# Last two batches of three attention passes: packed steps, and chunk scaling shared with GpSimd

### What does this kernel compute?

```python
feat = (h @ W).reshape(n, 4, 64)
e = leaky_relu(el[src] + er[dst], 0.2)        # one score per edge and head
emax = segment_max(e, dst)
ex = exp(e - emax[dst])
denom = segment_sum(ex, dst)
rst = segment_sum(ex / denom[dst] * feat[src], dst)
```

### What was edited?

Only batches 24 (`SPLIT`) and 25 (`LAST`) of a pass are treated differently. Of their chunks VectorE scales number 8, GpSimd seven (1, 3, 5, 7, 10, 12, 14) and ScalarE the eight others. In iteration 23 the mid steps of batch 24 stand in chunks 2 to 6 instead of 4 to 13, with `find` after chunk 5 instead of 11. The new steps of batch 25 leave iteration 23; in iteration 24 all steps of batch 25 stand between chunk 8 and the end.

```diff
-    BY_DVE = (4, 8, 12)
-    BY_ACT = tuple(k for k in range(CB) if k not in BY_DVE)
+    LAST, SPLIT = NBT - 1, NBT - 2
+    def by_dve(b):
+        return (8,) if b >= SPLIT else (4, 8, 12)
+    def by_pool(b):
+        return (1, 3, 5, 7, 10, 12, 14) if b >= SPLIT else ()
+    def by_act(b):
+        return tuple(k for k in range(CB) if k not in by_dve(b) + by_pool(b))
...
+            for b in range(SPLIT, NBT):
+                gp.wait_ge(exps, b + 1)
+                for k in by_pool(b):
+                    rows = rows_of(b, k).rearrange("p (h c) -> p h c", h=HEADS)
+                    gp.tensor_tensor(rows[:, :, 0:HC], rows[:, :, 0:HC], rows[:, :, HC:HW].broadcast_to([P, HEADS, HC]), ALU.mult).then_inc(scaled_last, 1)
...
-                old, mid, new = b >= 0, 0 <= b + 1 < NBT, b + 2 < NBT
+                old, mid, new = b >= 0, 0 <= b + 1 < NBT, b + 2 < LAST
...
-                        if k in (0, 4, 8):
+                        if b >= SPLIT:
+                            if k == 4:
+                                scale(b, 8)
+                        elif k in (0, 4, 8):
                             scale(b, k + 4)
                         add(b, k, windows)
+                    if b == SPLIT - 1:                 # VectorE
+                        make_hot(b * CB + k + RING)
+                        if k == 2: local_largest(SPLIT); grow(SPLIT)
+                        if k == 3: spread_back(SPLIT); with_there(SPLIT); leak(SPLIT); first_part(SPLIT)
+                        if k == 4: first_rest(SPLIT); second_part(SPLIT); third_part(SPLIT)
+                        if k == 5: carried(SPLIT); carried_leak(SPLIT); fall(SPLIT); fall_at_most(SPLIT)
+                        if k == 6: weigh(SPLIT); weigh_leak(SPLIT); below(SPLIT); below_at_most(SPLIT)
+                        continue
+                    if b == SPLIT:                     # VectorE
+                        make_hot(b * CB + k + RING)
+                        if k == 9: rising(LAST)
+                        if k == 11: top(LAST)
+                        if k == 13: local_largest(LAST); grow(LAST); ... ; second_part(LAST); third_part(LAST)
+                        if k == 14: carried(LAST); carried_leak(LAST); fall(LAST); fall_at_most(LAST)
+                        if k == CB - 1: weigh(LAST); weigh_leak(LAST); below(LAST); below_at_most(LAST)
+                        continue
...
+                    if b == SPLIT:                     # PE, after total(b, k)
+                        if k == 8: turn_terms(LAST)
+                        if k == 10: turn_back(LAST)
+                        if k == 12:
+                            for q in range(4): local_maxima(LAST, q)
+                        if k == CB - 1: find(LAST)
+                        continue
...
-                    if mid and k == 11:
+                    if mid and k == (5 if b == SPLIT - 1 else 11):
                         find(b + 1)
```

More of the change, by code:

```diff
@@ L2067, in attention_over_edges, with up_to @@
     PARTS = 3
-    BY_DVE = (4, 8, 12)
-    BY_ACT = tuple(k for k in range(CB) if k not in BY_DVE)
+    LAST, SPLIT = NBT - 1, NBT - 2
[5 more added lines that the diff above has]
+        return tuple(k for k in range(CB) if k not in by_dve(b) + by_pool(b))
+    def up_to(share, b, k):
+        return sum(len(share(before)) for before in range(b)) + share(b).index(k) + 1
     QUARTER = CB // 4
@@ L2095, in attention_over_edges @@
             st.sem(n) for n in ("index_in", "turn", "hot_in", "turned_in", "upto_in", "back_in", "tops_in", "maxima_in", "parts_in", "found_in"))
-        scored, exps, drop_in, factor_in, scaled, scaled_too, summed, added, own, pair_in = (
-            st.sem(n) for n in ("scored", "exps", "drop_in", "factor_in", "scaled", "scaled_too", "summed", "added", "own", "pair_in"))
+        scored, exps, drop_in, factor_in, scaled, scaled_too, scaled_last, summed, added, own, pair_in = (
+            st.sem(n) for n in ("scored", "exps", "drop_in", "factor_in", "scaled", "scaled_too", "scaled_last", "summed", "added", "own", "pair_in"))
         pick_in, flipped_out, flipped_in, there_out, there_in = (
@@ L2304, in _ @@
                     if old:
-                        if k in (0, 4, 8):
+                        if b >= SPLIT:
+                            if k == 4:
+                                scale(b, 8)
+                        elif k in (0, 4, 8):
                             scale(b, k + 4)
                         add(b, k, windows)
+                    if b == SPLIT - 1:
+                        make_hot(b * CB + k + RING)
+                        if k == 2:
+                            local_largest(SPLIT)
+                            grow(SPLIT)
+                        if k == 3:
+                            spread_back(SPLIT)
+                            with_there(SPLIT)
+                            leak(SPLIT)
+                            first_part(SPLIT)
+                        if k == 4:
+                            first_rest(SPLIT)
+                            second_part(SPLIT)
+                            third_part(SPLIT)
+                        if k == 5:
+                            carried(SPLIT)
+                            carried_leak(SPLIT)
+                            fall(SPLIT)
+                            fall_at_most(SPLIT)
+                        if k == 6:
+                            weigh(SPLIT)
+                            weigh_leak(SPLIT)
+                            below(SPLIT)
+                            below_at_most(SPLIT)
+                        continue
@@ new lines, in _ @@
+                    if b == SPLIT:
+                        make_hot(b * CB + k + RING)
+                        if k == 9:
+                            rising(LAST)
+                        if k == 11:
+                            top(LAST)
+                        if k == 13:
+                            local_largest(LAST)
+                            grow(LAST)
+                            spread_back(LAST)
+                            with_there(LAST)
+                            leak(LAST)
+                            first_part(LAST)
+                            first_rest(LAST)
+                            second_part(LAST)
+                            third_part(LAST)
+                        if k == 14:
+                            carried(LAST)
+                            carried_leak(LAST)
+                            fall(LAST)
+                            fall_at_most(LAST)
+                        if k == CB - 1:
+                            weigh(LAST)
+                            weigh_leak(LAST)
+                            below(LAST)
+                            below_at_most(LAST)
+                        continue
@@ L2365, in _ @@
                     a.wait_ge(exps, b + 1)
-                    for k in BY_ACT:
+                    for k in by_act(b):
                         for h in range(HEADS):
@@ L2408, in total @@
                 c = b * CB + k
-                if k in BY_DVE:
-                    pe.wait_ge(scaled_too, b * len(BY_DVE) + BY_DVE.index(k) + 1)
+                if k in by_dve(b):
+                    pe.wait_ge(scaled_too, up_to(by_dve, b, k))
+                elif k in by_pool(b):
+                    pe.wait_ge(scaled_last, up_to(by_pool, b, k))
                 else:
-                    pe.wait_ge(scaled, b * len(BY_ACT) + BY_ACT.index(k) + 1)
+                    pe.wait_ge(scaled, up_to(by_act, b, k))
                 if c >= BANKS:
@@ L2427, in _ @@
                         total(b, k)
+                    if b == SPLIT:
+                        if k == 8:
+                            turn_terms(LAST)
+                        if k == 10:
+                            turn_back(LAST)
+                        if k == 12:
+                            for q in range(4):
+                                local_maxima(LAST, q)
+                        if k == CB - 1:
+                            find(LAST)
+                        continue
                     if mid and k == 0:
```

### What did one profiled run look like?

How to read it: one execution, slowest core, us unless ns; L and a number is a source line. 1 busy time by engine, 2 the same in 40 slices (tenths; PEclk the granted TensorE clock), 3 DMA queues, 4 the chain that set the end, 5 groups by cost and what they waited for, 6 DMA issues and landing times. The chain is left out here.

```text
span 7468.4 us, 79314 instructions
## 1 busy us (share of the span) xinstructions
PE 4777.6 (64%) x22365; PEld 3341.0 (45%) x22365; DVE 3328.1 (45%) x11055; ACT 1906.4 (26%) x7025; POOL 2921.5 (39%) x3092
## 2 busy tenths in 40 slices
PE   0196666656665889655568466667746665466658
PEld 0054444444443854333345344546635454344435
DVE  6084444444445542344455344462234445344463
ACT  0091000100001321000021244442324444244433
POOL 3604444344443410366511444423254541545400
PEclk9597777777776989876789666668856666566669
DMA  0002222322223543323322333325433332333320
GB/s 28 3 15 71 75 73 73 71 76 74 76 72 77 194 142 162 118 84 85 78 86 94 89 86 86 87 50 177 156 90 87 90 85 68 86 85 89 87 39 26
DMA packets 288531, 632.59 MB, mean 85 GB/s; under 512 B 61550, under 2 KB 154620, under 8 KB 284668
## 3 DMA queue, kind: packets, MB, share of 16 engines
q0 software_dynamic: 140000, 368.06, 18.9%
q1 hardware_dynamic: 143532, 255.04, 10.1%
q10 hardware_dynamic: 4592, 4.59, 0.2%
HBM read 508.27 MB, written 119.19 MB: 84 GB/s over the span
## 5 line engine op out<-in xcount | busy, mean ns | idle before, releaser
L2144 POOL DMA_INDIRECT gat_edges_got<-wide_table,gat_edges_index x1248 | 1193.6, 956 | 1461.9 <-DVE gat_edges_index L2162 1088.4
L2415 PE MATMUL gat_edges_agg<-gat_edges_got,XN 128*128 128x260 f32 x2496 | 1106.1, 587 | 505.5 <-issue 306.7
L796 POOL DMA_INDIRECT sage_edges_got<-rows_table,sage_edges_index x832 | 790.6, 950 | 1166.3 <-DVE sage_edges_index L816 925.4
L2277 DVE TENSOR_TENSOR AGG<-AGG,gat_edges_agg 128x260 f32 x1248 | 526.5, 422 | 1062.6 <-PE gat_edges_agg L2415 483.1
L2415 PEld LDWEIGHTS gat_edges_agg<-gat_edges_got,XN 128*128 128x128 f32 x2496 | 642.0, 285 | 749.2 <-issue 571.0
L2369 ACT ACTIVATE gat_edges_got<-gat_edges_got 128x64 f32<-128x64 f32 x4056 | 976.6, 333 | 1.6 <-issue 1.6
L851 PE MATMUL sage_edges_agg<-sage_edges_got,sage_edges_hot 128*128 128x260 f32 x1664 | 637.3, 511 | 478.5 <-issue 379.8
L796 POOL DMA_INDIRECT rel_edges_got<-related_table,rel_edges_index x416 | 395.2, 950 | 635.6 <-SPq L74 395.7
L851 PEld LDWEIGHTS sage_edges_agg<-sage_edges_got,sage_edges_hot 128*128 128x128 f32 x1664 | 357.8, 246 | 602.7 <-issue 513.5
L838 DVE TENSOR_TENSOR AGG<-AGG,sage_edges_agg 128x260 f32 x832 | 350.0, 421 | 461.2 <-remote 282.7
L851 PE MATMUL rel_edges_agg<-rel_edges_got,rel_edges_hot 128*128 128x256 f32 x832 | 323.7, 523 | 289.1 <-issue 165.0
(11 more groups left out here) (482 smaller groups left out, 7549.2 us busy)
## 6 DMA issues: line engine op xcount, KB each, us to landing
ffn_experts_w1s<-in_L_ffn_W_dram SPq DMA_DIRECT2D x112, 512.0 KB
related_table<-rel_outs SPq DMA_DIRECT2D x25, 2048.0 KB
gat_edges_cold<-cold_hot SPq DMA_DIRECT2D x78, 512.0 KB
gat_edges_got<-wide_table,gat_edges_index POOLq DMA_INDIRECT x1248
ffn_weights_w<-in_L_ffn_w_dram SPq DMA_DIRECT2D x16, 1024.0 KB
sage_edges_got<-rows_table,sage_edges_index POOLq DMA_INDIRECT x832
cold_hot<-sage_edges_sort_flat SPq DMA_DIRECT2D x104, 128.0 KB
wide_table<-AGG SPq DMA_DIRECT2D x15, 650.0 KB
```

The source lines that it names most:

```text
L796: gp.indirect_dma_start(out=got[:, r, 0:D], out_offset=None, in_=table, in_offset=bass.IndirectOffsetOnAxis(ap=index[:, r:r + 1], axis=0)) ...
L2144: gp.indirect_dma_start(out=got[:, k, :], out_offset=None, in_=table, in_offset=bass.IndirectOffsetOnAxis(ap=index[:, k:k + 1], axis=0)).t ...
L2277: v.tensor_tensor(acc, acc, agg[:, c % BANKS, 0:TW], ALU.add).then_inc(added, 1)
L2415: nc.tensor.matmul(agg[:, c % BANKS, 0:TW], hot[:, c % RING, :], rows_of(b, k), start=True, stop=True).then_inc(summed, 1)
```

### What were the times without the change?

| What | us |
|---|---|
| Median of 3 runs (7476.49 to 7500.56) | 7492.63 |
| Profiled execution, its own time | 7470.09 |
| Span of its profile | 7468.4 |
| PE matmul busy | 4777.6 (64%) |
| VectorE busy | 3328.1 (45%) |
| GpSimd busy | 2921.5 (39%) |
| ScalarE busy | 1906.4 (26%) |

### Did it help?

The edit hardly moved the run time (+0.18%).

The changed kernel takes 7501.58 us (median of 42 runs, 7480.01 to 7524.18), the kernel before 7488.70 us (42 runs, 7472.06 to 7505.59). The ratio is 1.0018, with a 95% interval of 1.0012 to 1.0025: 13 us slower, and inside the 0.3% that was forecast as no difference. The profiled execution of the changed kernel took 7498.5 us, its span is 7496.8 us.

A forecast was written before the change was run, and what follows sets the result against it. It took a serial chain, not ScalarE alone, to bound each pass's end. Per pass, 1.5 us gained and 5.5 lost gave +4, +12 in all, about 7503 us; it predicted 7500, range 7476 to 7526.

The forecast's parts named there:

- the 0.3% that was forecast as no difference: Whole kernel: a time within 0.3% of the kernel before counted as no difference, given a chance of 0.63.
- ScalarE is not the sole limit of the time between two exponentials: End of each pass: ScalarE's 52 multiplies take 12.52 us, but exponentials start 20.3 us apart.
- the rest is one serial chain: Between exponentials: PE's local maxima, VectorE's additions, the next batch's steps and the find products follow one another; no separate size.
- the last exponential would come 5.5 us later: Batch 25, each pass: its exponential comes at about 7185 instead of 7179.75, counted as 5.5 us lost.
- The maxima were put at 7.0 us in one piece: PE, last batch: its local maxima begin at about 7173 in one piece and take 7.0 us.
- Batch 24's first thirteen additions: VectorE: the first comes near its old 7164.72; after twelve more, at about 7173, the last batch's maxima begin.
- From the end of the maxima to the exponential: Last batch: some 2.6 us of VectorE steps, find and weighing follow the maxima, with the exponential at about 7185.
- batch 24's steps would end about 2 us earlier and stretch batch 23's additions: Packed steps end about 2 us earlier but stretch batch 23's additions, leaving batch 24's first addition near its old time.
- the last batch would gain 1.5 us from its exponential to its last addition: Batch 25, each pass: with scaling shared, additions bound it, taking about 12.7 us instead of 14.2.
- GpSimd's multiplies might hold up VectorE's additions: Strongest way to slower: 0.73 us each, 14 a pass, add 10 us a pass; slower by over 0.3% had 0.26.
- +4 us a pass and +12 us: Net over the three passes: 1.5 us gained and 5.5 us lost in each, for about 7503 us.

### Why was the prediction right, and where its terms were off?

Main cause, as measured: the change is 13 us slower because the last batch's steps were packed together instead of standing one by one between the additions of the batch before. With the change kept and only these steps spread again the kernel took 0.9995 of the time before (interval 0.9984 to 1.0005); with everything packed it took 1.0035 on another chip, and on the same chip as 0.9995, with the steps packed but the chunks shared as before, 1.0032. From batch 23's exponential to the end of a pass that is 51.15 us spread against 56.82 packed, 5.7 us a pass. Of these the serial steps (VectorE's ten steps behind the maxima, PE's find products and VectorE's weighing, each waiting for the one before) make 4.55, and the maxima in one piece (PE's 32 products that find each chunk's largest score) 1.1: with the maxima alone spread the stretch took 55.70 us. By the timed runs (1.0035, 1.0021 and 0.9995 of the time before) the shares are nearer two thirds and one third.

Some 0.8 us of the 5.7 lie behind the last exponential, and there TensorE's clock was lower. With the steps spread, PE was busy for 5.78 of the 7.90 us before the last batch's products (7303.0 to 7310.9), and these started at a granted clock of 1.00 (2.4 GHz) in all three passes; with the serial steps packed it had been busy for 1.48 of 7.10 us (7320.3 to 7327.4), and they started at 0.50 (1.2 GHz) in all three. The last batch took 13.19 us in the first, 14.13 in the second and 13.97 in the changed kernel. The last passes of the first two, in the columns of the windows at the end of this section:

```profile
7310.96:7316.36 5.40, 5.36 (x19) 2.91 (x19) 3.41 (x8) 5.40 (x24) 3.15 (x6) 1.00 0.00 0
```

```profile
7327.48:7332.88 5.40, 5.40 (x13) 4.24 (x14) 3.34 (x7) 5.40 (x24) 3.14 (x6) 0.50 0.00 0
```

Packing batch 24's steps cost 1.75 us more by the stretches (51.15 against 49.40). Sharing the chunks pays by itself: alone it took 0.9981 of the time before (0.9970 to 0.9991), 14 us less. Once the steps are packed no gain of it is seen (56.82 us and 1.0035 with it, 57.04 us and 1.0032 without, on different chips). The ratios differ somewhat more than the stretches account for: 1.0035 less 0.9981 is about 41 us, three times 7.4 us of stretch is 22. The intervals are 9 us to either side, so part of that may be chance, and where the rest would lie stays open.

- That ScalarE is not the sole limit of the time between two exponentials, and that the rest is one serial chain: right. Its multiplies for batches 24 and 25 fell from 12.52 to 7.75 us each, and it then idled some 18 us between two exponentials.
- That the last exponential would come 5.5 us later, counted in the last pass: measured 5.4 us later after batch 23's exponential there (44.0 for 38.6 us), 6.3 in the mean of the passes. The sum held, but not its parts, so that it came out so near is in part luck. The maxima were put at 7.0 us in one piece; they took 5.47, 4.41 and 3.77 us in the three passes. Batch 24's first thirteen additions, put at about 31.8 us after batch 23's exponential, ended at 33.9. From the end of the maxima to the exponential the sum had 5.0 us (7180 to 7185); it took 6.8, because one chunk's product and addition stand between the maxima and the steps. One term too long and two too short nearly cancel. And the maxima, the largest term, make only 1.1 us of what packing costs.
- That batch 24's steps would end about 2 us earlier and stretch batch 23's additions: right. Batch 24's exponential came 1.75 us earlier in the mean of the passes (0.4 in the last), and batch 23's additions went on for 5.5 us behind it.
- That the last batch would gain 1.5 us from its exponential to its last addition, since its scaling is shared: this step failed. It took 13.85 us in the mean instead of 14.22, so 0.4, and in the last pass nothing (14.23 both times). The sum had additions 0.64 us apart from the first on. In the last pass PE did not deliver at that rate: its first products came at the lower clock (granted 0.51, window below), and the first additions stood about 0.87 us apart. With sharing alone the batch took 13.25 us.
- That GpSimd's multiplies might hold up VectorE's additions, for 7533 us: no. Additions beside them took 0.42 to 0.43 us, as always. With the steps packed and no multiply on GpSimd the kernel was no faster (1.0032).
- In all +4 us a pass and +12 us were forecast; the profiles show +6.0 a pass, the timed runs +12.9 us in all. (7492.63 and 12 make 7505, where the forecast's sum has 7503; the slip changes nothing.)

The two windows of the last batch in the changed kernel's last pass; columns: us, busy time (count) of PE, PE's weight loads, VectorE, ScalarE, GpSimd, granted clock, DMA share, GB/s:

```profile
7211.40:7216.80 5.40, 5.34 (x13) 4.25 (x14) 3.34 (x7) 5.40 (x24) 3.21 (x6) 0.51 0.00 0
7216.80:7224.30 7.50, 5.33 (x21) 3.15 (x19) 4.68 (x11) 1.30 (x6) 0.00 (x0) 1.00 0.00 1
```

### What carries over to other kernels?

Steps that form a chain cost little while they stand one by one between independent work, which fills their waits; packed together they cost every wait of the chain, on their own engine and on the engine that is fed by it. Moving the pack as a whole did not help here: eight chunks earlier the kernel took 1.0031 of the time before, in part because the maxima then ran at the lower clock. Relieving an engine pays only in stretches in which the next stage waits for it: find what releases the next stage's first instruction before moving work off the busiest engine. Of a change in two parts, time each part alone: here sharing the chunks alone gained 14 us (0.9981), and packing the steps alone lost about 24 (1.0032).

### What did the runs show of the hardware?

The same 32 products for the maxima, 128x128 by 128x4 in f32, took 3.77 us at a granted clock of 0.96, nearly the full 2.4 GHz, and 6.99 us at 0.50, the lower level of 1.2 GHz. These are the changed kernel and the one with the steps eight chunks earlier:

```profile
7199.40:7203.30 3.90, 3.85 (x33) 3.85 (x34) 0.43 (x1) 0.00 (x0) 0.00 (x0) 0.96 0.00 0
```

```profile
7313.00:7320.00 7.00, 7.00 (x34) 6.91 (x33) 0.77 (x3) 0.00 (x0) 0.00 (x0) 0.50 0.00 0
```

In the second the profile has PE busy without a break for 7.00 us, and the clock stays at 0.50; in the 5 us before, PE had been busy for 1.92 us, and before the first window for 4.08 of 5. The Trainium skill, "TensorE: Matmul & The Clock Gate", Part 1, says that the half rate is the default and that activity releases it. The first of these windows agrees; the second shows seven busy microseconds without a release, which that sentence does not lead one to expect, and no run here settles it.

VectorE's multiply by the factor, which reads two operands in SBUF, took 0.88 us where GpSimd was multiplying at the same time, for 0.43 us elsewhere; additions that read one operand from PSUM stayed at 0.42 to 0.43 us. In the kernels with sharing alone and with the last batch's steps spread again the same multiply took 0.54 to 0.62 us beside GpSimd. The view is the changed kernel's VectorE timeline:

```profile
7190.74 0.43 DVE L2319 TENSOR_TENSOR AGG<-AGG,gat_edges_factor 128x260 f32 x1 [1.37 <-issue]
...
7211.55 0.88 DVE L2319 TENSOR_TENSOR AGG<-AGG,gat_edges_factor 128x260 f32 x1 [1.59 <-issue]
```

The Trainium skill, "SBUF — State Buffer", section "SBUF: two separate sides", says that GpSimd and a VectorE operation with two SBUF inputs take one pair of ports in turn, each for a whole instruction. The trace agrees: 0.45 us longer, less than one of GpSimd's 0.61 us multiplies.
